# The order of the engines' steps in a three-stage decoder kernel, laid anew in six lists

## The edit

All lists are new. The loop's list (ORDER), FIRST, END and LAST are replaced, and two lists are added: SECOND for the round ahead of the loop and NEXT for the round behind it. In FIRST the conversions of the weights to their high halves (high_w) stand ahead of the steps of S, and the test of the masks (W.masks) stands much later. In the step names a missing number is a 0. VectorE gets some waits for batch 0, since steps that used to stand behind others in FIRST may now come ahead of them. No instruction of arithmetic is added or dropped. The diff, with the lists cut except FIRST:

```diff
--- before.py
+++ after.py
@@ -74,26 +74,26 @@
 
 
 ORDER = """
-S.qkv1 C.exp0 C.exp1 S.qkv2 S.rope1 S.keep_x C.transposed0 C.transposed1 S.rope2 S.qkv3 C.pv0 C.exp2 C.transposed2
-C.exp3 C.transposed3 C.exp4 C.exp5 S.high1 C.pv1 S.bias1 S.bias2 C.out0 S.transpose0 S.v_out S.low1 Q.ln_stats C.pv2
...
-S.scores0 C.pv14 C.pv15 S.mask1 S.mask2 S.transpose3 S.exp0 C.sums3 S.scores1 S.scores2 S.high4 S.transpose4 S.exp1
-C.wo S.low4 S.transpose5 S.recip0 C.x2_out S.recip1 F.ln_stats S.copy_p0 S.mask3 S.scores3 S.exp2 K.proj_k
-S.transpose_p0 K.rope_k K.proj_v S.scores4 S.pv0 S.copy_p1 S.transpose_p1 K.v_out F.ln_apply S.recip2 S.mask4
-K.spread0 K.keep K.proj_q K.rope_q F.transpose_x S.exp3 S.copy_p2 S.pv1 S.transpose_p2 K.spread1 F.low_x S.o_out0
...
+C.exp S.qkv1 S.rope1 S.v_out K.ln_stats S.bias1 S.keep_x S.qkv2 C.transposed C.transposed1 S.qkv3 S.rope2 C.exp1
+C.transposed2 C.pv K.ln_apply C.exp2 C.exp3 S.bias2 S.low1 C.out C.pv1 C.exp4 C.exp5 C.scale C.transposed3 S.transpose
...
+C.scale2 C.recip3 C.exp12 C.pv9 C.transposed11 S.low3 C.sums1 C.transposed12 C.pv10 C.pv11 C.exp13 S.mask1
+C.transposed13 C.out2 S.transpose2 C.exp14 C.scale3 C.transposed14 C.pv12 S.mask2 C.exp15 C.pv13 C.sums2 S.low4
+C.transposed15 S.transpose3 S.scores C.out3 C.pv14 S.high3 S.recip S.recip1 C.x2_out S.mask3 S.high4 C.pv15 F.ln_stats
+K.v_out K.rope_k S.scores1 F.ln_apply S.exp S.recip2 S.mask4 C.sums3 K.rope_q S.exp1 S.recip3 F.low_x S.mask5 K.zero_k
+S.scores2 S.transpose4 C.wo S.recip4 F.act S.mask6 S.scores3 S.transpose5 K.proj_k K.proj_v S.transpose_p S.scores4
+K.proj_q S.low_o S.copy_p K.max S.transpose_p1 S.exp2 F.act1 S.pv S.copy_p1 S.exp3 S.mask7 F.act2 S.recip5 S.o_out
...
-def steps_of(chains):
-
-    return [step for step in BODY if step[0] in chains]
-
+SECOND = [parsed(word) for word in """
+K.proj_k S.keep_x K.ln_stats S.bias1 S.qkv1 S.qkv2 S.transpose S.qkv3 S.qkv4 S.v_out K.ln_apply S.rope1 S.bias2
...
+NEXT = [parsed(word) for word in """
+S.qkv1 S.bias1 S.qkv2 S.rope1 C.transposed C.exp S.v_out C.transposed1 S.qkv3 C.transposed2 C.pv C.pv1 C.exp1
...
 FIRST = [parsed(word) for word in """
-S.transpose_x S.ln_stats S.bias0 S.bias1 S.ln_apply S.low_xn S.qkv0 W.high_w0 W.low_w0 W.turn0 S.rope0 S.high0
-W.tables W.high_w1 W.low_w1 W.high_w2 S.low0 S.low1 S.qkv1 S.qkv2 S.keep_x W.low_w2 W.turn1 S.rope1 W.high_w3
-S.transpose0 S.transpose1 S.v_out W.low_w3 W.turn2 W.high_w4 S.rope2 S.bias2 W.low_w4 S.bias3 W.turn3 W.high_w5 S.qkv3
-S.rope3 S.high1 S.high2 S.transpose2 W.low_w5 S.high3 S.qkv4 S.qkv5 S.scores0 W.masks S.low2 W.turn4 S.low3 S.rope4
-S.mask0 S.mask1 S.bias4 W.high_o0 S.transpose3 W.low_o0 W.high_o1 S.transpose4 S.exp0 S.scores1 S.high4 S.exp1
-S.transpose5 S.copy_p0 S.low4 S.scores2 S.transpose_p0 S.scores3 S.recip0 S.recip1 S.mask2 S.exp2 S.copy_p1
-S.transpose_p1 S.scores4 W.low_o1 S.mask3 S.mask4 S.recip2 S.recip3 W.sums0 S.pv0 S.transpose_p2 S.exp3 S.copy_p2
-S.exp4 Q.ln_stats S.o_out0 S.scores5 S.scores6 S.copy_p3 S.mask5 S.mask6 S.pv1 Q.ln_apply S.exp5 S.recip4 S.low_o0
-S.transpose_p3 Q.transpose_x S.scores7 S.pv2 S.transpose_p4 Q.low_xn W.sums1 S.o_out1 S.mask7 S.pv3 Q.qkv W.sums2
-S.copy_p4 W.totals S.low_o1 S.transpose_p5 S.exp6 S.exp7 S.wo0 S.recip5 S.wo1 S.pv4 S.pv5 S.copy_p5 Q.rope W.scales
-W.ternary0 S.recip6 S.recip7 S.o_out2 S.transpose_p6 S.transpose_p7 S.low_o2 S.pv6 W.ternary1 S.pv7 Q.bias S.low_o3
-S.copy_p6 S.copy_p7 Q.low S.x1_out W.ternary2 S.o_out3 S.wo2 Q.high S.wo3
+W.high_w S.transpose_x S.ln_stats W.tables W.high_w1 S.qkv W.high_w2 W.high_w3 W.high_w4 S.ln_apply W.turn S.low_xn
+S.qkv1 W.low_w W.low_w1 W.low_w2 S.rope W.low_w3 S.qkv2 S.high S.high1 W.turn1 S.qkv3 S.transpose W.high_o S.rope1
+W.high_w5 S.high2 S.low S.transpose1 S.qkv4 S.keep_x W.high_o1 S.rope2 W.turn2 S.v_out S.bias S.bias1 S.transpose2
+W.low_w4 W.turn3 S.low1 S.qkv5 S.rope3 S.high3 S.transpose3 S.scores S.exp S.bias2 S.transpose4 W.low_w5 S.scores1
+S.scores2 S.low2 S.high4 S.exp1 W.turn4 S.rope4 S.bias3 S.mask S.low3 S.scores3 S.bias4 S.mask1 S.transpose5 S.low4
+S.copy_p W.low_o S.recip S.transpose_p S.exp2 Q.ln_stats S.copy_p1 S.exp3 S.recip1 S.pv S.transpose_p1 S.mask2 S.mask3
+S.o_out S.scores4 S.scores5 S.pv1 S.transpose_p2 S.copy_p2 S.exp4 S.copy_p3 S.recip2 S.transpose_p3 W.low_o1 S.scores6
+S.recip3 S.mask4 S.scores7 S.exp5 W.sums Q.transpose_x S.pv2 Q.ln_apply S.pv3 S.o_out1 S.mask5 S.low_o Q.qkv W.sums1
+W.sums2 S.exp6 S.mask6 W.masks S.copy_p4 S.transpose_p4 S.low_o1 Q.low_xn W.totals S.copy_p5 S.transpose_p5
+S.transpose_p6 S.recip4 S.mask7 S.recip5 Q.rope S.pv4 S.pv5 S.wo W.scales S.exp7 S.recip6 W.ternary S.recip7 S.low_o2
+W.ternary1 S.transpose_p7 Q.bias S.pv6 S.low_o3 S.o_out2 W.ternary2 S.copy_p6 S.pv7 S.copy_p7 S.o_out3 Q.high S.wo1
+S.x1_out S.wo2 S.wo3 Q.low
...
 END = [parsed(word) for word in """
-K.proj_k K.rope_k C.transposed0 C.exp0 C.exp1 C.exp2 C.transposed1 C.transposed2 C.exp3 C.exp4 C.out0 C.pv0 C.exp5
...
+C.exp K.ln_stats C.scale K.rope_k C.exp1 C.transposed C.transposed1 K.proj_k C.transposed2 C.pv C.scale1 C.exp2 C.exp3
...
 LAST = [parsed(word) for word in """
-C.exp0 C.transposed0 C.exp1 C.exp2 C.transposed1 C.exp3 C.transposed2 C.exp4 C.pv0 C.transposed3 C.out0 C.pv1 C.pv2
...
+C.exp C.scale C.transposed C.exp1 C.exp2 C.transposed1 C.transposed2 C.pv C.pv1 C.transposed3 C.transposed4 C.pv2
...
@@ -290,10 +321,10 @@
 
         def rounds(eng, steps):
 
-            run(steps, steps_of("SKQ"), S=1, K=0, Q=2)
+            run(steps, SECOND, S=1, K=0, Q=2)
             with eng.Fori(2, B - 1) as i:
                 run(steps, BODY, S=i, K=i - 1, C=i - 2, F=i - 2, Q=i + 1)
-            run(steps, steps_of("SKCF"), S=B - 1, K=B - 2, C=B - 3, F=B - 3)
+            run(steps, NEXT, S=B - 1, K=B - 2, C=B - 3, F=B - 3)
             run(steps, END, K=B - 1, C=B - 2, F=B - 2)
             run(steps, LAST, C=B - 1, F=B - 1)
 
@@ -669,6 +700,8 @@
 
             def s_v_out(b, _):
                 wait(dve, "qkv_ps", b, 2)
+                if type(b) is int and b == 0:
+                    dve.wait_ge(d_row, 32)
                 v.scalar_tensor_tensor(out=v_sb[:], in0=QB[1], scalar=1.0 / WS, in1=rowb[:, R_V:R_V + 512],
                                        op0=ALU.mult, op1=ALU.add).then_inc(sg["v_sb"], 1)
 
@@ -680,6 +713,10 @@
                 n = r + 1 if r else 0
                 wait(dve, "qkv_ps", b, n + 1)
                 wait(dve, "lo", b, max(0, r - 1))
+                if type(b) is int and b == 0:
+                    dve.wait_ge(d_first, 32)
+                    if r:
+                        dve.wait_ge(tabs, 2)
                 for to, x, by in factors(r, QB[n % 3], rot[:, r % 2, :], rot_b[:, r % 2, :]):
                     v.tensor_tensor(to, x, by, ALU.mult).then_inc(sg["rope_mul"], 1)
 
```

More of the change, by code:

```diff
@@ L76 @@
 ORDER = """
-S.qkv1 C.exp0 C.exp1 S.qkv2 S.rope1 S.keep_x C.transposed0 C.transposed1 S.rope2 S.qkv3 C.pv0 C.exp2 C.transposed2
-C.exp3 C.transposed3 C.exp4 C.exp5 S.high1 C.pv1 S.bias1 S.bias2 C.out0 S.transpose0 S.v_out S.low1 Q.ln_stats C.pv2
-C.transposed4 C.transposed5 C.exp6 C.pv3 S.qkv4 C.transposed6 C.transposed7 S.low2 C.exp7 C.scale0 S.high2 C.pv4 C.pv5
-C.sums0 C.exp8 C.exp9 S.bias3 S.bias4 C.scale1 C.scale2 S.transpose1 S.low3 C.out1 K.ln_stats C.transposed8 C.pv6
-C.pv7 C.exp10 C.exp11 C.recip0 S.rope3 C.transposed9 C.exp12 S.qkv5 C.exp13 S.rope4 C.out2 C.recip1 C.recip2 C.pv8
@@ L82 @@
-C.transposed10 C.transposed11 C.scale3 C.pv9 C.sums1 S.mask0 C.transposed12 C.pv10 C.pv11 C.transposed13 S.transpose2
-C.transposed14 C.transposed15 C.recip3 C.exp14 C.exp15 S.high3 C.pv12 Q.ln_apply C.out3 C.sums2 K.ln_apply C.pv13
-S.scores0 C.pv14 C.pv15 S.mask1 S.mask2 S.transpose3 S.exp0 C.sums3 S.scores1 S.scores2 S.high4 S.transpose4 S.exp1
-C.wo S.low4 S.transpose5 S.recip0 C.x2_out S.recip1 F.ln_stats S.copy_p0 S.mask3 S.scores3 S.exp2 K.proj_k
-S.transpose_p0 K.rope_k K.proj_v S.scores4 S.pv0 S.copy_p1 S.transpose_p1 K.v_out F.ln_apply S.recip2 S.mask4
@@ new lines @@
+C.transposed2 C.pv K.ln_apply C.exp2 C.exp3 S.bias2 S.low1 C.out C.pv1 C.exp4 C.exp5 C.scale C.transposed3 S.transpose
+C.transposed4 C.exp6 C.recip C.pv2 Q.ln_stats C.exp7 C.pv3 S.high1 C.transposed5 S.qkv4 S.high2 S.low2 S.rope3 S.bias3
+C.exp8 C.out1 C.transposed6 C.scale1 C.pv4 C.recip1 C.exp9 C.pv5 C.transposed7 S.transpose1 C.sums C.transposed8
+C.exp10 C.transposed9 C.pv6 C.pv7 Q.ln_apply S.rope4 C.recip2 S.mask S.qkv5 S.bias4 C.exp11 C.transposed10 C.pv8
+C.scale2 C.recip3 C.exp12 C.pv9 C.transposed11 S.low3 C.sums1 C.transposed12 C.pv10 C.pv11 C.exp13 S.mask1
@@ new lines @@
+S.pv1 K.spread S.transpose_p2 K.max1 Q.low_xn F.transpose_x K.spread1 S.scores5 F.low F.act3 F.low1 S.exp4 F.low2
+F.tanh K.spread2 F.up_gate K.spread3 F.low3 S.recip6 K.max2 S.copy_p2 S.low_o1 K.max3 S.scores6 S.copy_p3 F.tanh1
+F.up_gate1 S.transpose_p3 S.exp5 Q.rope K.max4 F.tanh2 F.high F.up_gate2 K.scores S.o_out1 S.copy_p4 S.transpose_p4
```

(71 more changed lines are left out.)

## The computation

```python
def _layernorm(x, axis=-1, eps=1e-05):
    m = jnp.mean(x, axis=axis, keepdims=True)
    v = jnp.var(x, axis=axis, keepdims=True)
    return (x - m) / jnp.sqrt(v + eps)

# _L0_attn_ref
q, k = apply_rope(q), apply_rope(k)
scores = jnp.einsum('bkgsd,bktd->bkgst', qg, k) * SCALE
scores = scores * key_weights.reshape(1, NUM_KV, GROUP, 1, 1)
scores = jnp.where(causal, scores, -jnp.inf)
a = jax.nn.softmax(scores, axis=-1)
o = jnp.einsum('bkgst,bktd->bkgsd', a, v)
...
# _L0_xattn_ref
scores = jnp.einsum('bhqc,bhkc->bhqk', q, k) / math.sqrt(K_CHANNELS)
scores = jnp.where(attn_mask == 0, jnp.float32(-10000.0), scores)
p_attn = jax.nn.softmax(scores, axis=-1)
out = jnp.einsum('bhqk,bhkc->bhqc', p_attn, v)
...
# _L0_ffn_ref: wu, wg, wd are W_up, W_gate, W_down after this
scale = jnp.mean(jnp.abs(w)) + EPS
q = jnp.clip(jnp.round(w / scale), -1.0, 1.0) * scale
...
hidden = jax.nn.silu(up) * gate
return jnp.einsum('bse,de->bsd', hidden, wd)

# the layer
x = x + _L0_attn_ref(_layernorm(x, axis=-1), ...)
x = x + _L0_xattn_ref(_layernorm(x, axis=-1), ctx_2048, ...)
x = x + _L0_ffn_ref(_layernorm(x, axis=-1), ...)
```

## Where the time went without the edit

| what | value |
|---|---|
| times | 670.4, 670.07, 665.29 us (median 670.07) |
| span of the profiled execution | 663.2 us |
| TensorE (PE) busy | 557.4 us, 84% |
| VectorE (DVE) busy | 469.2 us, 71% |
| ScalarE (ACT) busy | 371.4 us, 56% |
| GpSimd (POOL) busy | 268.3 us, 40% |
| chain that ended last | PE 54%, DVE 14%, POOL 13%, issue 12%, ACT 5%, DMA 1% |

### One profiled run, no edit

How to read it: one execution, slowest core, us unless ns; L and a number is a source line. 1 busy time by engine, 2 the same in 40 slices (tenths; PEclk the granted TensorE clock), 3 DMA queues, 4 the chain that set the end, 5 groups by cost and what they waited for, 6 DMA issues and landing times.

```text
span 663.2 us, 13070 instructions
## 1 busy us (share of the span) xinstructions
PE 557.4 (84%) x4066; PEld 340.6 (51%) x4066; DVE 469.2 (71%) x1298; ACT 371.4 (56%) x991; POOL 268.3 (40%) x256
## 2 busy tenths in 40 slices
PE   1344765689999999999999999999999999886874
PEld 0113442455467545764676457645774476434434
DVE  3798685588479857985699569956995688459233
ACT  1236941693679357935794578457854785442422
POOL 1367263733743374236523653255334631001010
PEclk9965897799999999999999999999999999999997
DMA  8332300000000000000000000000000000000000
GB/s 315 141 134 86 113 1 8 1 10 10 2 9 3 17 0 5 3 16 0 0 8 8 8 0 8 8 8 0 8 8 2 1 10 10 1 2 2 9 1 9
DMA packets 6667, 16.38 MB, mean 25 GB/s; under 512 B 865, under 2 KB 4193, under 8 KB 5857
## 3 DMA queue, kind: packets, MB, share of 16 engines
q1 hardware_dynamic: 5184, 11.73, 5.0%
q10 hardware_dynamic: 1440, 4.08, 1.7%
HBM read 14.77 MB, written 1.05 MB: 24 GB/s over the span
## 4 chain that ended last, share of the span: by engine, by line
PE 54%; DVE 14%; POOL 13%; issue 12%; ACT 5%; DMA 1%; POOLq 0%; SPq 0%; DVEq 0%; ACTq 0%
PE PS L584 8%; PE PS L450 7%; PE PS L404 7%; PE PS L438 4%; PE PS L617 4%; POOL rot_b L1052 4%; DVE xnm L760 3%; POOL qs L316 3%; PE PS L532 3%; POOL rot L1054 3%; PE PS L569 3%; PE PS L461 3%; POOL ffw L1077 2%; PE PS L430 2%; PE PS L625 2%
## 5 line engine op out<-in xcount | busy, mean ns | idle before, releaser
L992 ACT ACTIVATE ffw<-PS 128x512 f32<-128x512 f32 x128 | 73.4, 596 | 93.4 <-PE PS L584 50.9
L778 DVE RECIPROCAL ffw<-PS 128x256 f32<-128x256 f32 x32 | 56.2, 1758 | 97.7 <-PE PS L591 97.6
L1067 POOL TENSOR_TENSOR ex<-ex,rinv 128x512 f32<-128x512 f32 x64 | 66.2, 1039 | 130.8 <-DVE rinv L708 130.8
L584 PE MATMUL PS<-ffw,vaug 128*32 128x256 f32 x512 | 105.7, 385 | 0.9 <-ACT ffw L992 0.9
L404 PE MATMUL PS<-wqkv,xnT 128*128 128x512 f16 x288 | 77.5, 416 | 33.7 <-DVE wqkv L835 24.7
L960 ACT ACTIVATE ex<-sm,nmax 128x128 f32<-128x128 f32 x256 | 99.8, 399 | 0.3 <-DVE nmax L702 0.2
L760 DVE TENSOR_REDUCE xnm<-PS 128x2 f32<-128x512 f32 x128 | 82.7, 682 | 5.6 <-PE PS L532 5.4
L1052 POOL TENSOR_TENSOR rot_b<-rot_b,rowb 128x512 f32<-128x512 f32 x40 | 55.5, 1387 | 54.1 <-DVE rot_b L684 53.8
L404 PEld LDWEIGHTS PS<-wqkv,xnT 128*128 128x128 f16 x288 | 28.0, 104 | 71.3 <-issue 35.0
L702 DVE CUSTOM_DVE_ANT_0 sm<-PS,k 128x128 f32<-128x128 f32 x256 | 57.9, 285 | 7.1 <-PE PS L430 5.8
L1077 POOL TENSOR_TENSOR ffw<-ffw 128x256 f32<-128x256 f32 x32 | 23.3, 728 | 94.8 <-DVE ffw L778 94.8
(11 more groups left out here) (125 smaller groups left out, 994.6 us busy)
## 6 DMA issues: line engine op xcount, KB each, us to landing
ffw<-in_w_qkv SPq DMA_DIRECT2D x6, 512.0 KB, 12.7
ffw<-in_w_o SPq DMA_DIRECT2D x2, 1024.0 KB, 6.1
rowb<-in_rows ACTq DMA_DIRECT2D x1, 1088.0 KB, 9.6
x_sb<-in_x SPq DMA_DIRECT2D x8, 128.0 KB, 2.0
ffw<-in_w_down SPq DMA_DIRECT2D x1, 1024.0 KB, 4.8
ffw<-in_w_up SPq DMA_DIRECT2D x1, 1024.0 KB, 4.7
ffw<-in_w_gate SPq DMA_DIRECT2D x1, 1024.0 KB, 4.9
ctx_sb<-in_ctx SPq DMA_DIRECT2D x8, 128.0 KB, 2.1
```

Source lines behind the costliest of these rows:

```text
L584: last = mm(Bk[hg % 2][32 * j:32 * j + 32, 0:T], vaug[:, m, h, :], xpT[:, h % 2, m, :], start=(m == 0), stop=(m == TB - 1))
L992: a.activation(ffw[:, 0, 512 * (h % 2):512 * (h % 2) + 512], Bk[2 + h % 2], ACT.Exp, scale=-1.0).then_inc(sg["xexp"], 1)
L1067: g_.tensor_tensor(ex[:, g % 2], ex[:, g % 2], r, ALU.mult).then_inc(sg["normed"], 1)
```

## Expected

The prediction took TensorE as nearly always busy in the loop, with slack only at the two ends. From 670 us it took 6 (first stage), 3 (round ahead of the loop) and 1 (behind it): 660 us, between 644 and 677.

## Timing with the edit

The edit saved 5.9% of the run time.

The kernel takes 631.05 us (median of 636.49, 631.13, 624.72 and 630.96) where the kernel before takes 668.87 us, measured beside it: 37.8 us less. The ratio is 0.9406, with a 95% interval of 0.935 to 0.9462. The profiled execution is the one of 636.49 us: one round of the loop, from 209.9 to 280.3 us, took 70.4 us in it and the others 63.9.

The account below looks back on a forecast made before the run.

Parts of the forecast that it names:

- In the loop nearly nothing is left to win by order: Five loop rounds: TensorE is busy for 329.7 of 338.7 us, so at most 9 us are idle there.
- The loop was set at zero in the sum: Loop: no gain, within 1 us a round, since waiting for a second softmax could cost what other steps win.
- 1 us had been put down for all three last rounds: Behind the loop: 1 us gain, since the chain there from sums to feed-forward is mostly dependence.
- the early conversions and the late mask test: First stage: converting early and turning masks late should bring low halves and first scores forward by some 8 us.
- the gain of the first stage: First stage: net gain 6 us, part being lost to the tables and to the ternary weights still closing the stage.
- the round ahead of the loop was forecast 3 us shorter: Round ahead of the loop: TensorE idles 10.9 of 53.0 us, of which its own list may win 3.
- The tables now ahead of the first normalization: First stage: the tables standing ahead of the first normalization lose part of the some 8 us brought forward.
- the new loop list would starve TensorE: Loop, worst case: 2.5 us lost in each of five rounds, setup gaining at most 3, giving 680 us; slower by over 1%: 0.15.

## Looking back

### Why the prediction was wrong

**The outcome and its cause.** The forecast was 660 us, between 644 and 677, and the kernel takes 631.05 us. The direction was right; the size was not, by 29 us. The main cause of the gain is that the new lists put the 16 head products of the cross-attention two by two on TensorE. Such a product has 32 output columns. Two that follow one another and write different groups of 32 PSUM partitions (column groups) run at the same time: 1.06 us for two heads, 1.05 us for one. The old loop list had 12 such slots a round and the new one 8. With the products set in pairs in the old lists, and nothing else, the kernel took 648.7 us beside 667.4, and a round of the loop 64.5 us in place of 67.7. With the pairs parted in the new lists it took 687.05 us (never under 679.25), 71.1 us a round. With the pairs kept as neighbours but both heads sent to the same 32 partitions and addresses a pair took 1.91 us, a round 69.3 us and the kernel 664.4 us. So it is where neighbours write that matters, and not some wait; whether the column group or the shared addresses hold the second head back was not separated.

**The step that failed.** "In the loop nearly nothing is left to win by order: TensorE is busy for 329.7 of 338.7 us over the five rounds, so at most 9 us are idle there." The bound took busy time as a fixed amount of work that order can't change. Order did change it: busy time is the time in which at least one matmul runs, and overlap makes it smaller. In one round it fell from 65.89 to 60.53 us with the same matmuls at the same 385 and 618 ns each, 4.4 us less in the cross-attention's head products (12.9 to 8.5) and 1.7 us less in the self-attention's (6.9 to 5.2), against 0.7 us more in the other groups together. The loop was set at zero in the sum and gave 5 x 3.8 = 19 us, and the round behind it, where 1 us had been put down for all three last rounds, gave 2.8 us more.

The profile before held the clue. Its timeline shows one head (x4) at 1.05 us and two neighbours (x8) at 1.06 us a few microseconds apart. All 128 heads alone would be 128 x 1.05 = 134 us and all in pairs 64 x 1.06 = 68 us; the group's busy time was 105.7 us, so 38 us were open to the order. In the kernel after it is 70.0 us, and with the pairs parted it was 134.5 us. The Trainium skill names both halves. "Perfetto Trace Analysis", section "Identifying the Most-Contended Engine", says that matmul busy time does not tell how close TensorE is to its limit; the trace agrees, since a round that was 97% busy lost 5.4 us of that. "TensorE: Matmul & The Clock Gate", Part 3 on packing small matmuls, says that matmuls of 32 output columns overlap when each writes another group of 32 PSUM partitions; the trace agrees with 1.06 us for two heads in different groups and 1.91 us in the same one.

**The setup.** The prediction expected the early conversions and the late mask test to bring the low halves and the first scores forward by some 8 us, and put the gain of the first stage at 6 us because part would be lost again. The first half was right: VectorE begins the last low half of these weights at 41.6 us in place of 49.3, and the first scores come at 46.0 us in place of 53.1. The second half was not, since nothing was lost again: the last conversion of the ternary weights begins at 91.9 us in place of 101.7, and the stage became 9.8 us shorter (TensorE begins the next round at 95.0 us in place of 104.8); the round ahead of the loop was forecast 3 us shorter and became about 3.8 us shorter (in all, 159.5 to 145.9 us until the end of the two). TensorE's wait for the low halves fell from 24.7 to 9.3 us. The tables now ahead of the first normalization cost less than feared: the first projection begins at 16.33 us in place of 13.93, but four of the six projections then follow as one block of 8.04 us. The two setup lists alone made the kernel 12.0 us faster (655.4 us); which of their moves did it was not tried one by one.

**The loop's waits.** The prediction feared that the new loop list would starve TensorE, at the worst by 2.5 us a round; the 680 us that this gave lay outside its own range. TensorE's idle time in a round did grow, from 1.8 to 3.4 us, so 1.6 of the 5.4 us were given back. With the pairs alone in the old lists it was 2.4 us; which of the other moved steps does the rest was not tried.

**The last rounds.** Here the forecast of next to nothing was near the mark except for the first of the three. END went from 47.7 to 46.4 us and LAST from 50.3 to 52.0 us in the profiles, although the head products take 8 slots in each in place of 13 and 12. TensorE is idle for 25.5 of 100.2 us there in the kernel before, so a slot less of work need not end the kernel sooner. But the clock may hide what the order brings: it fell from 1.00 to 0.91 in END and from 0.87 to 0.78 in LAST. With the old lists unchanged in both stages they took 98.0 us together in the kernel before and 102.5 us, at 0.96 and 0.81, in the kernel with only the setup lists new; with the head products paired they took 100.4 us in one kernel and 97.4 us in another, LAST at 0.78 and 0.86. What the pairs are worth in the last two rounds stays open.

**The sum.** 13.6 us from the first two stages, 19 from the loop, 2.8 from the round behind it and -0.4 from the last two make 35 us; 37.8 us were measured. The other 2.8 us lie between the profiles and the medians: the profile of the kernel before spans 663.2 us, where its median execution took 668.87 us, and that of the kernel after would span 628.2 us without its disturbed round, where the median is 631.05 us. With only the new setup lists and the pairs in the old lists the kernel took 632.3 us, 37.3 us less than the kernel before beside it, against 37.8 us for the whole change, so what is left for its other moves is within the intervals.

### What to carry to other kernels

Before TensorE's busy share is taken as a floor, look in the timeline at what one narrow product costs alone and what two cost as neighbours, and hold the group's busy time against its count at either price. Where small matmuls write different groups of 32 PSUM partitions, put them directly after one another in program order: here moving some of the 16 head products a few steps in one engine's order took 3.2 us from a round of 67.7 us that was 97% busy. In the last two rounds, where TensorE was idle for a quarter of the time, no gain of the same move could be told from the changes of the clock.

### What the hardware showed

- Float32 matmuls of 32 output columns and 128 rows overlap with a neighbour in another column group (1.06 us for the 8 matmuls of two heads, 1.05 us for the 4 of one; 1.54 us for the last pair of a round in the old lists, which had waited for ScalarE). Two matmuls of another kind between them end that: with 0.39 us of transposed scores between two heads each head takes its own 1.05 us.
- Neighbours that write the same column group and the same addresses still save something: 1.91 us in place of 2 x 1.05 us. The cause wasn't looked for.
- The order in which the steps reach TensorE moved its busy time over the whole kernel from 557.4 us to 525.8 us with the same 4066 matmuls.
- The granted clock in the last round moved between 0.78 and 0.87 from one profile to the next. The same list took 50.3 us at 0.87 and 53.3 us at 0.81, another 49.9 us at 0.86 and 53.5 us at 0.78.
